# A decoder layer on one core: the expert dispatch moved from two stages of its own into the attention rounds

## The chip, the cores and the metric

The kernel runs on 1 core of a Trainium2 chip, as one launch. The metric is device time in microseconds (us) from one execution of the whole program; several executions are timed and their median is given. The core has five engines that work side by side and meet only at semaphores: TensorE (PE, with its weight loads PEld), VectorE (DVE), ScalarE (ACT), GpSimd (POOL) and SyncE (SP, which only issues transfers). All numbers are float32.

## The reference, cut to what matters

The layer is an RWKV-7 time mix, a cross-attention and a mixture of 8 experts, each followed by a normalisation. What the change touches is the last third: every one of the 32*256 = 8192 rows goes to the two experts with the largest router logits.

```
h  = layernorm(x  + rwkv7(x))                 # 32 batches of 256 rows, C = 256
h  = layernorm(h  + cross_attention(h, ctx))  # this h is "x2" in the kernel
logits = h @ moe_router                       # 8192 x 8
top2, expert_ids = top_k(logits, 2); weights = softmax(top2)
rows sorted by expert; per expert: (silu(x w13_gate) * (x w13_up)) @ w2
out = layernorm(h + sum over the two experts of weight * expert(h))
```

## The kernel before

The program is a row of stages, each a block in which every engine has its own instruction list, with a barrier between: `constants`, `project` (the projections of the time mix), `scan` (the recurrence, 256 steps), `attend` (the rest of the time mix, the cross-attention and the router), `dispatch`, `scatter`, `experts` and `finish` (the last normalisation).

**scan** also carries two side loads on SP's queue, in `others(i)`: a sixteenth of the expert weights `w13` (L757) and a sixteenth of a zero fill of `xs_d` (L758), the DRAM list of rows that the experts read. `xs_d` holds 136 tiles of 128 rows (`SLOTT` = 136): rows sorted by expert, each expert's part padded to whole tiles, each row 256 values, its row number and its weight (`RW` = 258).

**attend** is a software pipeline over 32 batches. Round j does the time mix's end for batch j, the first norm for batch j-1, scores and softmax for batch j-2, and for j-3 and j-4 the output projection, the second norm and the router. The same round is written out once for each engine, in `round_`, in a fixed order: PE's list turns x2 and the time mix's zz, then computes scores 0, values, the output projection, scores 1, the router (`times(c_p, x2_t, router, NE)`, L1168), and so on; DVE's list interleaves four times a max and a subtraction over one block of scores (`shift`, L1309 and L1313, from PSUM tile `sc_p` into `pr`) with the sums, norms and copies of the other batches; POOL multiplies the keys by a mask (`k_own`, L1406), makes zz in four steps (L1411 to L1418) and x1b (L1422). SP loads `o_in` (L1058), `x_in`, `ctx_in` and `bg_in`. ACT copies the router's logits of a batch into a table `logits` of 64 tiles by 8 experts (L1232). The first 4 and last 4 rounds are written out; the 28 between run in a loop of two rounds.

**dispatch** begins when all logits are there. On DVE, with a semaphore wait behind each step (helper `then`), it picks the two largest logits per row, makes masks, counts per tile and expert, prefix sums over the tiles, the place (`slots`) of each row in `xs_d` and a list of which expert each tile of `xs_d` belongs to (`pair_experts`). SP loads the experts' second weights `w2` meanwhile (L1471, four transfers of 1 MB).

**scatter** copies the rows: for each of 64 tiles SP loads x2 back from DRAM into two halves of a buffer (L1601), DVE fills in row numbers, weights and places (L1609 to L1612), and POOL sends both halves with two indirect transfers to the places in `xs_d` (L1625), 128 in all, in rounds of four buffers.

**experts** goes over the 136 tiles of `xs_d`: SP loads tile j (L1691) and its row numbers and weights (L1693) from row j*128, PE turns it and does the three products, POOL adds the result to x2 in DRAM by an indirect transfer that accumulates (L1780). PE reads which expert a tile belongs to from `pair_experts` (L1703), two tiles at a time.

What orders the work around the change is the text of these lists: each engine takes its own in order, and a wait holds back all that stands behind it.

Of the kernel before, what the change touches and what calls it, by code (L numbers as in the profile page):

```python
# [15 lines left out]
F32 = mybir.dt.float32  # L16
# [6 lines left out]
P = 128  # L23
# [18 lines left out]
RW = C + 2  # L42


def decoder_kernel(nc, d, out):

    ctx = ExitStack()
    with ctx:
# [6 lines left out]
        xs_d = dram("xs_d", (SLOTT * P, RW))  # L55
# [11 lines left out]
        s_xs0 = nc.alloc_semaphore("s_xs0")  # L67
# [7 lines left out]
        scan(nc, d, ident, nident, zero, coef_d, o_d, w13, xs_d, s_w13, s_xs0)  # L75
        logits = sb("logits", [P, NT, NE])
        mark = nc.snapshot_sems()
        attend(nc, d, ident, o_d, bg_d, x2_d, logits)
        reuse_semaphores(nc, mark)
        w2 = sb("w2", [P, NE * (MD // P), C])  # L80
        s_w2 = nc.alloc_semaphore("s_w2")
        slots = sb("slots", [P, 2, NT], U32)
        gates = sb("gates", [P, 2, NT])
        pair_experts = sb("pair_experts", [1, SLOTT // 2], I32)
        dispatch(nc, d, logits, slots, gates, pair_experts, w2, s_w2)
        scatter(nc, x2_d, slots, gates, ids, xs_d, s_xs0)
        experts(nc, ident, w13, w2, s_w13, s_w2, pair_experts, xs_d, x2_d)
# [597 lines left out]
def scan(nc, d, ident, nident, zero, coef_d, o_d, w13, xs_d, s_w13, s_xs0):  # L685
# [3 lines left out]
    with ctx:  # L689
# [28 lines left out]
        xs_v = xs_d.rearrange("(n p) c -> p n c", p=P)  # L718
        ZN = SLOTT // (NBK // 2)
        assert NE * CC == NBK // 2 and 0 < SLOTT - ZN * NBK // 2  # L720
# [28 lines left out]
        with nc.Block() as block:  # L749
            @block.sync  # L750
            def _(sp):
# [18 lines left out]
                sp.dma_start(xs_v[:, ZN * NBK // 2:], zero[:].unsqueeze(1).broadcast_to([P, SLOTT - ZN * NBK // 2, RW])).then_inc(s_xs0, 16)  # L770
# [161 lines left out]
def attend(nc, d, ident, o_d, bg_d, x2_d, logits):  # L932

    ctx = ExitStack()
    with ctx:
# [53 lines left out]
        lden_t = sb("lden_t", [P, CC * T])  # L989
# [5 lines left out]
        norms = {n: [sb(f"{n}_{k}", [P, TT, w]) for k, w in (("bn6", 6), ("mv", 2), ("lv", 1), ("rstd", 1))] for n in ("n1", "n2")}  # L995

# [10 lines left out]
        S = {n: nc.alloc_semaphore("a_" + n) for n in names.split()}  # L1007

# [17 lines left out]
        def rounds(eng, round_):  # L1026

            for j in range(4):
                round_(j, j % 2, True, j >= 1, j >= 2, j >= 3, j >= 4)
# [895 lines left out]
```

## Time and profile before

| | us |
|---|---|
| median of 3 timed runs | 3634.86 (3634.26 to 3638.37) |
| the profiled execution, its own time | 3634.21 |
| its span, first to last instruction | 3632.2 |
| project and constants, 0 to 471 | 471 |
| scan, 471 to 1736 | 1265 |
| attend, 1736 to 2563 | 827 |
| dispatch, 2563 to 2597 | 34 |
| scatter, 2597 to 2766 | 169 |
| experts with most of finish, 2766 to 3614 | 848 |

| engine | busy us | share |
|---|---|---|
| PE | 3150.7 | 87% |
| DVE | 2455.1 | 68% |
| POOL | 1930.7 | 53% |
| ACT | 964.7 | 27% |

The span is what the profile's times run over; what lies between it and the execution's own time (2.0 us) is outside all instructions. The shares are means over stages with quite different limits, so they say little by themselves: the stages are read one by one. In a row of the timeline the first number is the start, the second the busy time, then engine, line, operation and tile, and in brackets how long the engine had been idle before and what released it. A PE clock of 1.00 is 2.4 GHz and of 0.50 is 1.2 GHz.

### The profile page before, as it was taken

Reading aid. Unit: us, or ns where it says so; the run is one execution under the profiler, and the core shown is the slowest. Engines: PE = TensorE matmul, PEld = TensorE weight load, DVE = VectorE, ACT = ScalarE, POOL = GpSimd, SP = SyncE. Lnnn points to the kernel's source line nnn. Section 1 sums busy time; section 2 is a strip of 40 time slices with the busy share of each in tenths; the row PEclk is TensorE's granted clock in tenths of the full one; section 3 lists DMA queues with packets and bytes.
Section 4 is the critical chain, followed back from the end, with each engine's and each line's share of the span. In section 5 each row is a group of like instructions: output and inputs, shape, how many; then the busy total and the mean of one; then the engine's idle time right before and its main releaser. Section 6 shows DMA issues by size and latency. Waiting matters only on the chain. (4 is left out here: it accounts for less than half of the span.)

```text
span 3632.2 us, 48241 instructions
## 1 busy us (share of the span) xinstructions
PE 3150.7 (87%) x13336; PEld 1885.9 (52%) x13337; DVE 2455.1 (68%) x4161; ACT 964.7 (27%) x2103; POOL 1930.7 (53%) x1966
## 2 busy tenths in 40 slices
PE   7999969999999999999588988898104999999992
PEld 6888824444444444444355555555102666666661
DVE  5888879999999999999377777777311222322226
ACT  5888800000000000000255555555000111111111
POOL 4666678888888888888233333332374222222220
PEclk9999989999999999999799999999557999999996
DMA  3555531211211211211211222111473332323336
GB/s 119 182 171 170 173 112 61 93 58 58 78 58 58 95 58 58 78 58 53 75 57 50 60 60 57 54 55 33 134 208 104 45 46 45 45 45 45 46 45 195
DMA packets 264553, 299.31 MB, mean 82 GB/s; under 512 B 71616, under 2 KB 241984, under 8 KB 260416
## 3 DMA queue, kind: packets, MB, share of 16 engines
q1 hardware_dynamic: 217024, 238.90, 21.7%
q0 software_dynamic: 25728, 34.75, 5.7%
q10 hardware_dynamic: 21760, 25.17, 2.0%
q8 instruction: 19, 0.31, 0.0%
q14 instruction: 22, 0.18, 0.0%
HBM read 153.64 MB, written 145.10 MB: 82 GB/s over the span
## 5 line engine op out<-in xcount | busy, mean ns | idle before, releaser
L797 POOL TENSOR_TENSOR sc_z<-sc_ou,sc_coef 128x512 f32<-128x512 f32 x510 | 538.3, 1055 | 187.3 <-DVE sc_ou L813 187.3
L863 PE MATMUL sc_state<-sc_z,nident 128*128 128x512 f32 x1020 | 544.6, 616 | 40.8 <-POOL sc_z L797 40.1
L776 POOL TENSOR_TENSOR sc_x<-sc_coef 128x512 f32<-128x512 f32 x512 | 540.3, 1055 | 10.3 <-DMA sc_coef<-coef_d 10.3
L863 PE MATMUL sc_state<-sc_x,ident 128*128 128x512 f32 x1024 | 525.0, 595 | 19.1 <-POOL sc_x L776 18.9
L1780 POOL DMA_INDIRECT x_d<-e_y,e_to x136 | 211.2, 1553 | 596.4 <-ACT e_y L1761 574.6
L813 DVE TENSOR_REDUCE sc_ou<-sc_prod 128x64 f32<-128x1024 f32 x510 | 486.5, 954 | 17.5
L1795 DVE COPY e_h_t<-e_ht_p 128x512 f32<-128x512 f32 x136 | 94.0, 691 | 418.5 <-PE e_ht_p L1726 418.5
L863 PEld LDWEIGHTS sc_state<-sc_z,nident 128*128 128x128 f32 x1020 | 174.1, 188 | 359.0 <-POOL sc_z L797 290.8
L914 ACT COPY sc_ou<-sc_o_p 128x128 f32<-128x128 f32 x64 | 13.9, 269 | 1258.7 <-PE sc_o_p L868 1258.7
L846 DVE TENSOR_TENSOR sc_prod<-sc_state,sc_coef 128x1024 f32<-128x1024 f32 x256 | 312.7, 1221 | 48.9 <-DMA o_d<-sc_ou 16.2
L868 PEld LDWEIGHTS sc_o_p<-sc_r_prod,ident 128*128 128x128 f32 x1024 | 194.5, 190 | 212.3 <-issue 208.4
L1406 POOL TENSOR_TENSOR k_own<-k_t,own 128x480 f32<-128x480 f32 x64 | 62.2, 993 | 437.9 <-DVE k_t L1349 437.9
L868 PE MATMUL sc_o_p<-sc_r_prod,ident 128*128 128x256 f32 x1024 | 292.1, 379 | 0.4 <-issue 0.4
L1718 PE MATMUL e_gate_p<-w,e_x_t 128*128 x544 | 257.6, 596 | 1.8 <-DVE e_x_t L1790 1.8
L1733 PE MATMUL e_y_p<-w,e_h_t 128*128 x1088 | 257.5, 380 | 0.9 <-DVE e_h_t L1795 0.9
L1718 PE MATMUL e_up_p<-w,e_x_t 128*128 x544 | 256.0, 593 | 0.0
L1309 DVE TENSOR_REDUCE mx<-sc_p 128x8 f32<-128x960 f32 x128 | 147.5, 1152 | 146.8 <-PE sc_p L1098 146.6
L863 PEld LDWEIGHTS sc_state<-sc_x,ident 128*128 128x128 f32 x1024 | 194.7, 191 | 94.4 <-issue 47.6
L1713 PE MATMUL e_xt_p<-ident,e_x 128*128 128x128 f32 x272 | 52.2, 274 | 191.1 <-DMA e_x<-xs_d 191.1
L1733 PEld LDWEIGHTS e_y_p<-w,e_h_t 128*128 128x128 f32 x1088 | 196.2, 190 | 22.7 <-issue 1.7
L839 DVE TENSOR_TENSOR sc_prod<-sc_state,sc_coef 128x512 f32<-128x512 f32 x254 | 174.8, 688 | 43.3 <-PE sc_state L863 43.2
L1761 ACT ACTIVATE e_y<-e_y_p,e_to 128x256 f32<-128x256 f32 x136 | 64.4, 473 | 486.4 <-PE e_y_p L1733 479.4
(235 smaller groups left out, 5500.0 us busy)
## 6 DMA issues: line engine op xcount, KB each, us to landing
coef_d<-coef SPq DMA_DIRECT2D x64, 768.0 KB, 4.4
sc_coef<-coef_d SPq DMA_DIRECT2D x32, 1536.0 KB, 6.2
xs_d<-zero SPq DMA_DIRECT2D x17, 1032.0 KB, 11.3
e_x<-xs_d SPq DMA_DIRECT2D x136, 128.0 KB, 2.1
bg_in<-bg_d SPq DMA_DIRECT2D x32, 512.0 KB, 3.9
sx_row<-x_d SPq DMA_DIRECT2D x64, 256.0 KB, 3.2
x_in<-in_x_dram SPq DMA_DIRECT2D x32, 256.0 KB, 5.2
bg_d<-gate SPq DMA_DIRECT2D x64, 128.0 KB, 1.7
```

The costliest lines, as they stand in the source:

```text
L776: ins = pool.tensor_tensor(wide(x[:, r % 2, h]), by_i(coef[:, slot(r, V_)].rearrange("p (h f i) -> p h f i", h=HQ, f=2)[:, :, h]), by_j(co ...
L797: pool.tensor_tensor(wide(z[:, h]), by_i(ou[:, U_AT, :, h]), by_j(coef[:, slot(r, B_)]), ALU.mult).then_inc(z_ok[h], 1)
L813: return dve.tensor_reduce(dst, src, AX.X, ALU.add)
L839: dve.tensor_tensor(wide(prod[:, h, 1]), wide(state[h][:]), by_j(coef[:, slot(r, A_)]), ALU.mult).then_inc(a_ok[h], 1)
L846: dve.tensor_tensor(prod[:, h], state[h][:].unsqueeze(1).broadcast_to([P, 2, W]), by_j(two, 2 * HQ), ALU.mult).then_inc(prod_ok[h], 1)
L863: return pe.matmul(state[h][:], weights[:], src, start=start, stop=True, skip_group_check=True)
L868: last = pe.matmul(o_p[s][:, 0:TB // 2 * G], ident[:], r_prod[:, s, j].rearrange("p n f g -> p (n f g)"), start=j == 0, stop=j == D - 1)
L1309: dve.tensor_reduce(m, view, AX.X, ALU.max).then_inc(S["mx"], 1)
L1718: last = pe.matmul(bank[:], x_t[:, s, c], w13[:, bass.ds(e * (CC * 2 * MD) + (c * 2 + half) * MD, MD)], start=c == 0, stop=c == CC - 1)
L1733: last = pe.matmul(y_p[s][:, 0:C], h_t[:, s, m], w2[:, bass.ds(e * MC + m, 1)].rearrange("p o n -> p (o n)"), start=m == 0, stop=m == MC - 1)
L1780: pool.indirect_dma_start(x2_d, bass.IndirectOffsetOnAxis(to[:, m, 0:1], 0), y[:, s], None, compute_op=ALU.add).then_inc(added, 16)
L1795: dve.tensor_copy(h_t[:, s], ht_p[:]).then_inc(ht_ok, 1)
```

## The change

The zero fill of `xs_d` in scan goes, and so do the stages dispatch and scatter. Attend does their work, two batches (four tiles, `GT`) at a time:

- **Places.** Each expert has a fixed region of `CAP` = 8320 rows in `xs_d`, so a row's place is known as soon as the rows before it are counted. A running count `seen` is kept per partition; `ranks` on PE turns counts into places with two small matmuls per pair of batches.
- **DVE** gets three pieces, each a chain of small steps with a semaphore wait behind most: `choose_first` (7 steps, odd rounds, behind the reduction L1338), `choose_second` (10 steps, even rounds, behind L1326) and `list_rows` (7 steps, even rounds, behind L1338).
- **POOL** sends the 8 half tiles of a pair (`send`) at the head of its odd rounds, **SP** loads the four tiles of x2 twice over into `send_row` in its odd rounds, behind waits for the store of x2 and for the sends that used the buffer before. **ACT** copies the ranks and computes the weights' exponent.
- **At attend's start** SP issues the four loads of w2 and a small zero block behind the weight loads and ahead of the first `o_in`. Six rounds instead of four are written out ahead of the loop.
- **At attend's end** the last pair is chosen, ranked and sent, SP writes a zero block behind each expert's rows, and DVE makes `pair_experts` and a new table `tile_rows`, which has the first row of each tile.
- **experts** on SP reads `tile_rows` before each tile's load.

```diff
+CAP = B * T + P
+GT = 2 * TT
-        xs_d = dram("xs_d", (SLOTT * P, RW))
+        xs_d = dram("xs_d", (NE * CAP + P, RW))
...
                 def others(i):
                     sp.dma_start(w13[:, bass.ds(i * (2 * MD), 2 * MD)], w13_v[bass.ds(i * P, P)]).then_inc(s_w13, 16)
-                    sp.dma_start(xs_v[:, bass.ds(i * ZN, ZN)], zero[:].unsqueeze(1).broadcast_to([P, ZN, RW])).then_inc(s_xs0, 16)
...
+                for n in range(4):
+                    part = slice(n * (NE * MD // P // 4), (n + 1) * (NE * MD // P // 4))
+                    sp.dma_start(w2[:, part], w2_v[:, part]).then_inc(s_w2, 16)
+                sp.dma_start(xs_d[NE * CAP:], zero[:]).then_inc(padded_ok, 16)
                 sp.wait_ge(S["wld"], 16 * len(loads))
...
+                    if r and par == 1:
+                        wait(sp, "x2_st", (j - 3) * 16)
+                        for half in range(2):
+                            if not (isinstance(i, int) and i == 2):
+                                sp.wait_ge(sent[half], 64 * (i - 2))
+                            for t in range(TT):
+                                n = half * TT + t
+                                sp.dma_start(send_row[:, n, :, 0:C],
+                                             x2_d[bass.ds((j - 5) * T + n * P, P)].unsqueeze(1).broadcast_to([P, 2, C])).then_inc(row_ld, 16)
...
+                sp.wait_ge(end_ok, 1)
+                for e in range(NE):
+                    row = sp.value_load(end_row[0:1, e:e + 1], min_val=0, max_val=NE * CAP - P)
+                    sp.dma_start(xs_d[bass.ds(row, P)], zero[:]).then_inc(padded_ok, 16)
+                sp.wait_ge(padded_ok, 16 * (NE + 1))
...
+                def ranks(k):
+                    cols = c_p[:, GT * NE:2 * GT * NE]
+                    pe.wait_ge(chosen, (k + 1) * CHOSEN)
+                    pe.matmul(cols, before[:], both[:].rearrange("p n e -> p (n e)"), start=True, stop=False)
+                    return pe.matmul(cols, ones[:], seen[:, 0:GT].rearrange("p n e -> p (n e)"), start=False, stop=True)
...
-                        times(c_p, x2_t, router, NE).then_inc(S["lg"], 1)
+                        last = times(c_p, x2_t, router, NE)
+                        if m and par == 0:
+                            last = ranks(i - 3)
+                        last.then_inc(S["lg"], 1)
...
+                def choose_first(k):
+                    base = k * CHOSEN
+
+                    def then(n, ins):
+                        ins.then_inc(chosen, 1)
+                        dve.wait_ge(chosen, base + n)
+
+                    dve.wait_ge(S["lg_ok"], (k + 1) * 2)
+                    then(1, dve.tensor_tensor(seen[:, 0], seen[:, GT - 1], both[:, GT - 1], ALU.add))
+                    then(2, dve.tensor_reduce(top[:, 0], logits[:], AX.X, ALU.max))
+                    then(3, dve.tensor_tensor(eq[:], logits[:], per_tile(top[:, 0]), ALU.is_equal))
+                    then(4, dve.scalar_tensor_tensor(cand[:], eq[:], -float(NE), per_expert(e8_row[:]), ALU.mult, ALU.add))
+                    then(5, dve.tensor_reduce(idx[:, 0], cand[:], AX.X, ALU.min))
+                    then(6, dve.tensor_tensor(mask[:, :, 0], per_expert(e_row[:]), per_tile(idx[:, 0]), ALU.is_equal))
+                    then(7, dve.scalar_tensor_tensor(rest[:], mask[:, :, 0], -3e38, logits[:], ALU.mult, ALU.add))
...
+                    then(13, dve.tensor_tensor(both[:], mask[:, :, 0], mask[:, :, 1], ALU.add))
+                    for n in range(GT - 1):
+                        then(14 + n, dve.tensor_tensor(seen[:, n + 1], seen[:, n], both[:, n], ALU.add))
...
+                def list_rows(k):
...
+                    dve.wait_ge(rank_ok, k + 1)
+                    dve.wait_ge(row_ld, (k + 1) * (16 * GT))
+                    then(1, dve.tensor_tensor(own_rank[:], mask[:], rank[:, 0:GT].unsqueeze(2).broadcast_to([P, GT, 2, NE]), ALU.mult))
+                    then(2, dve.tensor_reduce(slot_f[:], own_rank[:], AX.X, ALU.add))
+                    dve.tensor_copy(send_at[:], slot_f[:]).then_inc(listed, 1)
+                    dve.wait_ge(ex_ok, k + 1)
+                    then(4, dve.tensor_scalar(den[:], ex[:], 1.0, None, ALU.add))
+                    then(5, dve.reciprocal(send_row[:, :, 0, C + 1], den[:]))
...
+                def send(k):
+
+                    pool.wait_ge(listed, (k + 1) * LISTED)
+                    pool.wait_ge(row_ld, (k + 1) * (16 * GT))
+                    pool.sem_inc(S["passed"], 1)
+                    for n in range(GT):
+                        for c in range(2):
+                            pool.indirect_dma_start(xs_d, bass.IndirectOffsetOnAxis(send_at[:, n, c:c + 1], 0),
+                                                    send_row[:, n, c], None).then_inc(sent[n // TT], 16)
...
+                    if m and par == 1:
+                        send(i - 3)
...
-def dispatch(nc, d, logits, slots, gates, pair_experts, w2, s_w2):
...
-def scatter(nc, x2_d, slots, gates, ids, xs_d, s_xs0):
...
-                    sp.dma_start(x[:, s], xs_d[bass.ds(j * P, P), 0:C]).then_inc(ld[s], 16)
+                    row = sp.value_load(tile_rows[0:1, bass.ds(j, 1)], min_val=0, max_val=NE * CAP)
+                    sp.dma_start(x[:, s], xs_d[bass.ds(row, P), 0:C]).then_inc(ld[s], 16)
```

DVE, the middle of an odd round of attend's loop, before (a_ss is the sum of squares of the time mix, mx and pr the max and the difference of a block of scores):

```order
L1338 TENSOR_REDUCE a_ss<-a_sq 128x32
...
L1309 TENSOR_REDUCE mx<-sc_p 128x8
L1313 TENSOR_TENSOR pr<-sc_p,mx 128x960
```

and now, with line numbers of the changed kernel (REGISTER_ALU computes the value that the next wait looks for):

```order
L1477 TENSOR_REDUCE a_ss<-a_sq 128x32
...
L1377 TENSOR_TENSOR m_seen<-m_seen,m_both 128x8
...
L1378 TENSOR_REDUCE m_top<-m_logits 128x4
L1374 REGISTER_ALU
L1379 TENSOR_TENSOR m_eq<-m_logits,m_top 128x32
...
L1383 SCALAR_TENSOR_TENSOR m_rest<-m_mask,m_logits 128x32
...
L1446 TENSOR_REDUCE mx<-sc_p 128x8
L1450 TENSOR_TENSOR pr<-sc_p,mx 128x960
```

The seven steps stand between the reduction and the third block of scores, so everything behind them in DVE's round is later by what they take; in even rounds `list_rows` stands at the same place.

POOL, from the end of an even round to the odd one's keys, before and now (zz is the time mix's product, x1b the sum that enters the second norm, k_own the masked keys):

```order
L1418 TENSOR_TENSOR zz<-zz,bg_in 128x512
L1422 TENSOR_TENSOR x1b<-x1,bo_row 128x512
L1012 ISA
L1406 TENSOR_TENSOR k_own<-k_t,own 128x480 x2
```

```order
L1623 TENSOR_TENSOR zz<-zz,bg_in 128x512
L1627 TENSOR_TENSOR x1b<-x1,bo_row 128x512
L1594 ISA
L1595 REGISTER_ALU
L1599 DMA xs_d<-m_send_row,m_send_at 66688x258 x8
L1043 ISA
L1611 TENSOR_TENSOR k_own<-k_t,own 128x480 x2
```

Eight indirect sends now stand between x1b and the keys, once in two rounds.

SP at attend's start, before and now (b_k is the last of the weight loads; o_in and bg_in are the first batch's inputs):

```order
L1050 DMA b_k<-in_L0_xattn_bk_dram 128x2x1
L1058 DMA o_in<-o_d 128x4x64 x2
L1066 DMA bg_in<-bg_d 128x2x512
```

```order
L1081 DMA b_k<-in_L0_xattn_bk_dram 128x2x1
L1085 DMA w2<-in_L0_ffn_moe_w2_dram 128x8x256 x4
L1086 DMA xs_d<-zero 128x258
L1094 DMA o_in<-o_d 128x4x64 x2
L1111 DMA bg_in<-bg_d 128x2x512
```

The four large loads stand between the last weight load and the first batch's input on the same queue.

## Rows read from the trace of the kernel before

**Rows 1.** Busy time by stage: attend, scatter, experts (columns in the first line)

```profile
core 0: us, PE busy (x) PEld busy (x) DVE busy (x) ACT busy (x) POOL busy (x), PEclk, DMA share, GB/s
1736.00:2563.00 827.00, 704.66 (x5216) 455.68 (x5216) 594.08 (x997) 440.85 (x897) 264.94 (x229) 0.96 0.19 55
...
2597.00:2766.00 169.00, 0.00 (x0) 0.00 (x0) 25.27 (x180) 0.21 (x1) 123.09 (x128) 0.50 0.67 196
2766.00:3614.00 848.00, 794.55 (x2992) 490.56 (x2992) 267.54 (x550) 153.97 (x298) 211.21 (x136) 0.97 0.33 56
```

**Rows 2.** Timeline of one round of attend's loop

```profile
2456.34 1.16 DVE L1309 TENSOR_REDUCE mx<-sc_p 128x8 f32<-128x960 f32 x1 [2.44 <-PE sc_p L1098]
...
2457.64 1.16 DVE L1313 TENSOR_TENSOR pr<-sc_p,mx 128x960 f32<-128x960 f32 x1
...
2461.13 1.16 DVE L1309 TENSOR_REDUCE mx<-sc_p 128x8 f32<-128x960 f32 x1 [1.73 <-PE sc_p L1098]
...
2469.49 1.93 POOL L1406 TENSOR_TENSOR k_own<-k_t,own 128x480 f32<-128x480 f32 x2 [13.77 <-DVE k_t L1349]
...
2472.49 0.68 DVE L1367 TENSOR_TENSOR zz<-oc,rs 128x512 f32<-128x512 f32 x1
...
2478.71 0.66 PE L1079 MATMUL a_p<-ident,zz 128*128 128x128 f32 x4 [0.54 <-POOL zz L1418]
...
2480.42 1.16 DVE L1309 TENSOR_REDUCE mx<-sc_p 128x8 f32<-128x960 f32 x1 [2.37 <-PE sc_p L1098]
```

**Rows 3.** Timeline around attend's end and the start of experts

```profile
2560.21 1.87 PE L1086 MATMUL c_p<-router,x_t 128*128 128x8 f32 x8 [0.68 <-ACT x_t L1223]
2562.12 0.17 ACT L1232 COPY logits<-c_p 128x16 f32<-128x16 f32 x1 [1.96 <-PE c_p L1086]
...
2765.77 0.36 SPq L1691 DMA_DIRECT2D e_x<-xs_d  x1
```

**Rows 4.** All of line L1625, the sends: ns min/median/max, then landing

```profile
L1625 POOL DMA_INDIRECT xs_d<-sx_row,sx_at x128: 956/960/1185, 2597.8 to 2761.0; - x128
...
DMA to landing us min/median/max: 2.5/3.6/5.0
```

**Rows 5.** Timeline of dispatch: two small steps and one wide one

```profile
2582.52 0.17 DVE L1539 CAST cnt_i<-d_cnt 128x8 int32<-128x8 f32 x1
2582.72 0.17 DVE L1540 TENSOR_SCALAR cnt_i<-cnt_i 128x8 int32<-128x8 int32 x1
...
2590.97 1.27 DVE L1560 TENSOR_REDUCE te<-past 1x136 f32<-1x1088 f32 x1
```

**Rows 6.** Line L1471, w2's four loads: issue ns, first and last start, landing

```profile
L1471 SPq DMA_DIRECT2D w<-in_L_ffn_moe_w_dram x4: 368/1066/2904, 2563.4 to 2566.0; - x4
...
DMA to landing us min/median/max: 5.6/9.4/11.9
```

**Rows 7.** Timeline of attend's start: last weight load issued, first input used

```profile
1741.54 0.47 SPq L1050 DMA_DIRECT2D b_k<-in_L_xattn_bk_dram  x1
...
1749.45 0.69 DVE L1320 TENSOR_REDUCE mu<-o_in 128x32 f32<-128x512 f32 x1 [11.78 <-DMA o_in<-o_d]
```

**Rows 8.** Line L846 in scan: what its engine waited for before it, us and times

```profile
  DMA o_d<-sc_ou: 16.2, 27
```

**Rows 9.** Line L1703 in experts: ns min/median/max of PE's load of a number

```profile
L1703 PEldq TENSOR_LOAD <-pair_experts x69: 297/382/573, 2768.1 to 3561.2; - x69
```

**Rows 10.** Timeline: the same two DVE operations with POOL busy, and with POOL idle

```profile
2451.53 1.78 DVE L1299 TENSOR_SCALAR x<-y,n_mv,n_rstd 128x256 f32<-128x256 f32 x2 [0.70 <-ACT n_rstd L1215]
...
2468.10 0.73 DVE L1299 TENSOR_SCALAR x<-y,n_mv,n_rstd 128x256 f32<-128x256 f32 x2
```

**Rows 11.** Line L1780 in experts, the accumulating indirect transfers: ns min/median/max

```profile
L1780 POOL DMA_INDIRECT x_d<-e_y,e_to x136: 1550/1554/1612, 2783.7 to 3568.0; - x136
```

**Rows 12.** Busy time in two stretches of 6 us early in attend

```profile
1796.00:1802.00 6.00, 2.68 (x20) 2.08 (x18) 1.20 (x3) 3.77 (x7) 5.08 (x5) 1.00 0.00 1
1802.00:1808.00 6.00, 5.96 (x44) 2.97 (x45) 2.91 (x3) 2.11 (x3) 1.22 (x1) 0.72 0.27 89
```

More of the change, by code:

```diff
@@ L74, in decoder_kernel @@
         reuse_semaphores(nc, mark)
-        scan(nc, d, ident, nident, zero, coef_d, o_d, w13, xs_d, s_w13, s_xs0)
-        logits = sb("logits", [P, NT, NE])
+        scan(nc, d, ident, nident, coef_d, o_d, w13, s_w13)
+        w2 = sb("w2", [P, NE * (MD // P), C])
+        pair_experts = sb("pair_experts", [1, SLOTT // 2], I32)
+        tile_rows = sb("tile_rows", [1, SLOTT], I32)
+        s_w2 = nc.alloc_semaphore("s_w2")
         mark = nc.snapshot_sems()
-        attend(nc, d, ident, o_d, bg_d, x2_d, logits)
+        attend(nc, d, ident, zero, ids, o_d, bg_d, x2_d, xs_d, w2, s_w2, pair_experts, tile_rows)
         reuse_semaphores(nc, mark)
[L80 to L87, printed above, removed]
+        experts(nc, ident, w13, w2, s_w13, s_w2, pair_experts, tile_rows, xs_d, x2_d)
         finish(nc, x2_d, out)
@@ L682, in _, with scan @@
                 batches(pool, rows)
-def scan(nc, d, ident, nident, zero, coef_d, o_d, w13, xs_d, s_w13, s_xs0):
+def scan(nc, d, ident, nident, coef_d, o_d, w13, s_w13):
     ctx = ExitStack()
@@ L929, in _, with attend @@
                     act.wait_ge(stored[s], 16 * (NBK // 2))
-def attend(nc, d, ident, o_d, bg_d, x2_d, logits):
+def attend(nc, d, ident, zero, ids, o_d, bg_d, x2_d, xs_d, w2, s_w2, pair_experts, tile_rows):
     ctx = ExitStack()
@@ L1192, in round_ @@
                         turn_probs(j - 2, 1, range(SG))
+                pe.wait_ge(m_const, 6)
                 rounds(pe, round_)
+                wait(pe, "lg_ok", B)
+                ranks(NG - 1)
+                pe.wait_ge(ended, 1)
+                pe.matmul(c_p[:, 2 * GT * NE:(2 * GT + 1) * NE], ones[:], seen[:, GT], start=True, stop=True).then_inc(ranked, 1)
             @block.scalar
@@ L1338, in round_ @@
                         dve.tensor_reduce(ss[:], heads(sq[:]), AX.X, ALU.add).then_inc(S["ss"], 1)
+                    if m and par == 0:
+                        list_rows(i - 3)
+                    if r and par == 1:
+                        choose_first(i - 2)
                     if b:
@@ L1378, in _, with then @@
                 rounds(dve, round_)
+                choose_second(NG - 1)
+                dve.tensor_tensor(seen[:, GT], seen[:, GT - 1], both[:, GT - 1], ALU.add).then_inc(ended, 1)
+                list_rows(NG - 1)
+                dve.tensor_copy(end_row[:], rank[0:1, GT]).then_inc(end_ok, 1)
+                count = [0]
+                def then(ins):
+                    ins.then_inc(table, 1)
+                    count[0] += 1
+                    dve.wait_ge(table, count[0])
+                wide = [1, SLOTT, NE]
@@ L1380, in _ @@
+                then(dve.tensor_copy(pair_experts[:], te_pair[:]))
             @block.gpsimd
             def _(pool):
+                pool.iota(e_int[:], pattern=[[1, NE]], base=0, channel_multiplier=0).then_inc(m_const, 1)
+                pool.iota(j_int[:], pattern=[[P, SLOTT]], base=0, channel_multiplier=0).then_inc(m_const, 1)
+                pool.memset(ones[:], 1.0)
+                pool.memset(before[:], 1.0).then_inc(S["own"], 1)
+                pool.wait_ge(S["own"], 1)
+                pool.affine_select(out=before[:], in_=before[:], compare_op=ALU.is_gt, fill=0.0, base=0,
+                                   pattern=[[1, P]], channel_multiplier=-1).then_inc(m_const, 1)
@@ L1382, in _ @@
                 pool.memset(own[:], 1.0).then_inc(S["own"], 1)
-                pool.wait_ge(S["own"], 1)
+                pool.wait_ge(S["own"], 2)
                 for half in range(2):
@@ L1631, in experts @@
-def experts(nc, ident, w13, w2, s_w13, s_w2, pair_experts, xs_d, x2_d):
+                send(NG - 1)
+                for half in range(2):
+                    pool.wait_ge(sent[half], 64 * NG)
+def experts(nc, ident, w13, w2, s_w13, s_w2, pair_experts, tile_rows, xs_d, x2_d):
     ctx = ExitStack()
```

317 lines of the change are left out of this document (123 added, 194 removed).

## The prediction, made before the changed kernel was run

> **What bounds the kernel now.** I read the busy time by stage first, because the shares of the whole span mix stages with different limits. In attend PE works 705 of 827 us, in experts 795 of 848, and in scatter not at all: there POOL is busy 123 of 169 us, with 128 instructions and nothing else [rows 1]. So the two stages between attend and experts are time in which the main engine stands still. The timeline at their edges gives their length: the last logits are copied by 2562.12 + 0.17 = 2562.3, and experts issues its first load at 2765.8 [rows 3], **203.5 us** later.
>
> Then I read what sets the length of a round in attend, since that is where the work goes. A round runs from one first block of scores on DVE to the next, 2456.34 to 2480.42: **24.1 us** [rows 2]. DVE waits for PE in only two places that matter, 2.4 us before the first block and 1.73 us before the second [rows 2]. The first of these is no free room: DVE makes zz (2472.49), POOL's four steps follow, PE turns zz, having waited for POOL until 2478.71, and only then computes the scores that DVE takes at 2480.42 [rows 2]. So from the second block to zz DVE is the chain, and from zz to the first block of the next round POOL and PE are; what delays DVE between the second block and zz makes the round longer by just that. The 1.73 us are real room, because those scores come from PE's own list. POOL has most room: 13.77 us of waiting before its keys [rows 2].
>
> **The change, part by part.** Durations are from the profiled execution, whose own time was 3634.2 us; the median of the three runs is 3634.9, so a forecast from the one holds for the other to 0.7 us.
>
> *Removed: 203.5 us.* What is left at attend's end for the last pair of batches is a chain. The three DVE pieces are 24 steps. A small step comes 0.20 us after the one before, for 0.17 us of work [rows 5], so 4.8 us. PE makes three small products for ranks and totals; the router's four took 1.87 us there [rows 3], so 1.4. ACT copies twice, 0.17 each [rows 3]. With hand-overs that is 7 us. Then POOL sends eight half tiles: 128 sends began between 2597.8 and 2761.0 [rows 4], one every 1.285 us, so the last begins 9.0 us after the first, and experts began 4.8 us after the last one's start (landing 3.6 [rows 4] and a barrier). SP then reads a number before its first load, 0.38 us by PE's row for the same instruction [rows 9]. Together 21.2 us. Beside the sends run DVE's tables, some 30 small steps and four wide ones of 1.27 [rows 5], 11 us against 12.6 for the sends to land, and SP's eight zero blocks, each a number and an issue (0.38 [rows 9] + 0.36 [rows 3]), 6 us and a landing: both are covered, though the tables only just. Saved: 203.5 - 21.2 = **182.3 us**. If each send took 1.55 us, as the accumulating ones do [rows 11], and each step 0.31 (below), the tail would be 29 us; with no hand-overs 18. Ends: 174.5 and 185.5.
>
> *Added in attend's rounds.* `choose_first` (7 steps, odd rounds) and `list_rows` (7 steps, even rounds) stand between the second block and zz, so they cost their whole length: 1.4 us each at 0.20 a step. `choose_second` (10 steps, 2.0 us) stands ahead of the second block, where DVE waits 1.73 us anyway, and costs 0.3. That is 3.1 us for a pair of batches. The last odd round's choice is in the tail above and the drain rounds have idle DVE time, so I count 14 pairs: **43 us**. Lower end: only the 0.17 us of work in each step and `choose_second` hidden, 2.4 x 14 = 33. Upper end: inside attend's loop a waiting step can start later; pr begins 0.14 us after mx ends at 2457.50 [rows 2], which would make a step 0.31 and a pair 5.7, so 80. I take the dispatch row's 0.20, because it is the nearest: the same engine, small tiles, the same wait behind each step.
>
> *Sends and loads in the rounds.* Eight sends of 1.285 us are 10.3 us on POOL, once in two rounds, behind x1b. POOL is free from 2469.49 - 13.77 = 2455.7, and the keys need only be done when zz comes at 2473.2, so with their 1.93 us they may start at 2471.2 [rows 2]. That is room for 15.5 us, and 16.9 with the 1.4 us by which DVE's part has moved: covered, also at 1.55 us a send. If it were not covered, zz would be late, and with it PE's turn and the next first block. SP's four row loads stand behind two waits, for the store of x2 and the earlier sends, with `bg_in` queued behind them; `bg_in` waits for zz in any case. Its next `o_in` comes after that, so I count nothing. PE's two small products and ACT's two small steps fall in even rounds, where DVE is later by `list_rows` anyway: nothing.
>
> *Attend's start.* The four loads of w2 go out ahead of the first `o_in`. SP had its weight loads out at 1742.0, and DVE had the first input at 1749.45, after 11.78 us of waiting [rows 7]. In dispatch the four were issued from 2563.4 to 2566.0 and took up to 11.9 us to land [rows 6], so 14.5 us in all, on the same 16 engines. Now they would be done at 1756.5 and the input lands about 1 us behind them: **+8 us**. Ends: 0, if the small load slips past, and 14.5.
>
> *Scan without its zero fill.* DVE waits in scan for the store of o_d, 16.2 us in 27 places [rows 8]; the fill is issued once for two stores, so it can't be the cause of 27 waits. I count nothing; the bound is a gain of 16.
>
> *Experts.* A tile takes about 6.2 us (848 over 136) [rows 1], and SP's load of a tile is issued when the tile two before it is turned. The new read of a number, 0.38 [rows 9], is covered by that lead.
>
> Sum: 3634.2 - 182.3 + 43 + 8 = **3503 us**. All lower ends together give 3482, all upper ends 3554.
>
> **Rivals.** *Sends slowed beside DVE.* DVE's two normalisations take 1.78 us with POOL at work and 0.73 with POOL idle [rows 10], 2.4 times as long. If the sends suffered the same, one would take 2.34 us and come every 2.67, so eight would take 21.3 us against room for 16.9: 4.4 us later in each of 15 odd rounds, 66 us, and 11 more for the eight of the tail: **3580**. Against it: 128 sends beside 180 DVE instructions never took more than 1.185 us, and in the median 0.960 [rows 1, 4].
>
> *Slower: a send holds POOL until its rows have landed.* Then one comes every 3.6 + 0.33 us, eight take 31.4, and each odd round is 14.5 us longer, 218 us for 15, and the tail by 21: **3742**. It decides from 3.1 us between sends: then eight take 24.8, 7.9 more than the room, and 15 times that with 8 x 1.8 for the tail is all the 131 us that the rest saves. For it: in attend DVE is busier (594 of 827 us) than in scatter (25 of 169) [rows 1]. Against it: in scatter the sends did not wait for each other's landing [rows 4]. The Trainium skill has a rule that would bring this about (SBUF — State Buffer, "SBUF: two separate sides" and the part on the bandwidth pool behind it): a transfer whose descriptors GpSimd writes is shut out while VectorE holds the port that they share, and one of about 620 ns took about 3100. By that figure, an estimate, eight sends at 3.1 + 0.33 us would take 27.4 and the time would be about 3680. The rows on the normalisation agree that there is such a port [rows 10]; those on the sends show none of it [rows 4], but DVE's copies there were very short, so the rule keeps a small chance.
>
> *PE's clock falls.* Early in attend, after 6 us in which PE worked 2.68, the granted clock was 0.72 for the next 6 [rows 12], so some 3.4 us at 1.2 GHz and 1.7 us of PE's work lost. If each of 28 longer rounds had such a dip: 47 us and **3550**. Against it: the rounds keep PE busy much more than that, 705 of 827 us over the stage [rows 1], and the pieces lengthen a round by only 1.4 to 1.7 us.
>
> *Scan gains.* If the fill did cause the 16.2 us: **3487**.
>
> **How the numbers follow.** The forecast as worked out: 0.77; slowed sends 0.08; the clock 0.06; scan 0.05; slower 0.04. The range leaves out the two send cases and the far ends of the sum, and takes in the rest: 3480 to 3556. A change of 0.2%, 7 us, is about what a measurement here can tell from none. All but the one rival are faster by far more; 0.01 is left for an accident of terms that meets zero. Faster 0.95, within 0.01, slower 0.04.
>
> **What would show it.** Right: no stage without PE between attend and experts, some 21 us from the last logits to the first tile's load; rounds of about 25.5 us in the loop, odd and even alike; the keys on POOL still waiting for DVE in odd rounds; the first `o_in` used about 8 us later; scan as long as before. Wrong: small steps in the loop at 0.3 us or more, sends above 2 us in attend, zz waiting for POOL's queue, a granted clock below 1.00 in the loop, or a longer tile in experts.

## The result, and the profile after

| | us |
|---|---|
| before, median of 4 runs | 3636.09 (3634.26 to 3638.37) |
| after, median of 4 runs | 3511.66 (3510.22 to 3512.69) |
| ratio, with its 95% interval | 0.9657 (0.964 to 0.9674) |
| forecast | 3503 (3480 to 3556) |

The change made the kernel faster by 124 us; the forecast lies 133 below the same median, and its terms make 131. The span of the profiled execution is 3510.4 us, its own time 3511.97.

Busy time by stage of the changed kernel: attend with its tail, then experts over as many us as in [rows 1].

```profile
core 0: us, PE busy (x) PEld busy (x) DVE busy (x) ACT busy (x) POOL busy (x), PEclk, DMA share, GB/s
1736.00:2644.00 908.00, 717.34 (x5282) 465.15 (x5282) 670.04 (x1415) 445.70 (x930) 390.46 (x362) 0.95 0.31 93
2644.00:3492.00 848.00, 794.26 (x2992) 490.68 (x2992) 267.79 (x550) 153.71 (x298) 212.01 (x136) 0.97 0.33 56
```

From attend's start to experts' start were 1030 us (1736 to 2766), now 908; experts is as long as it was. PE does nearly the same work there (705 and 717 us); what has gone is the stretch in which it stood still.

A group of instructions from the page, on which the prediction had placed a zero (columns: busy us and mean ns of one, then idle time ahead of them, what ended most of it, and for how many us):

```profile
L839 DVE TENSOR_TENSOR sc_prod<-sc_state,sc_coef 128x1024 f32<-128x1024 f32 x256 | 312.8, 1222 | 48.9 <-DMA o_d<-sc_ou 16.5
```

Scan's wait for the store of o_d is 16.5 us, against 16.2 [rows 8], though the zero fill is gone.

DVE and POOL in one even and one odd round of the loop (timeline; the rows that the text below speaks of):

```profile
2190.61 0.68 DVE L1510 TENSOR_TENSOR zz<-oc,rs 128x512 f32<-128x512 f32 x1
...
2200.98 0.68 DVE L1463 SCALAR_TENSOR_TENSOR oc<-mu,o_in 128x512 f32<-128x512 f32 x1
...
2203.68 1.16 DVE L1446 TENSOR_REDUCE mx<-sc_p 128x8 f32<-128x960 f32 x1
...
2207.74 0.65 DVE L1477 TENSOR_REDUCE a_ss<-a_sq 128x32 f32<-128x512 f32 x1
...
2209.54 1.16 DVE L1446 TENSOR_REDUCE mx<-sc_p 128x8 f32<-128x960 f32 x1
...
2216.29 0.68 DVE L1510 TENSOR_TENSOR zz<-oc,rs 128x512 f32<-128x512 f32 x1
...
2223.83 0.99 POOL L1599 DMA_INDIRECT xs_d<-m_send_row,m_send_at  x1 [0.15 <-issue]
...
2232.73 0.96 POOL L1599 DMA_INDIRECT xs_d<-m_send_row,m_send_at  x1 [0.30 <-issue]
2233.07 0.65 DVE L1477 TENSOR_REDUCE a_ss<-a_sq 128x32 f32<-128x512 f32 x1
...
2235.26 1.16 DVE L1446 TENSOR_REDUCE mx<-sc_p 128x8 f32<-128x960 f32 x1
...
2239.02 1.93 POOL L1611 TENSOR_TENSOR k_own<-k_t,own 128x480 f32<-128x480 f32 x2 [5.33 <-DVE k_t L1492]
...
2242.02 0.68 DVE L1510 TENSOR_TENSOR zz<-oc,rs 128x512 f32<-128x512 f32 x1
...
2242.78 1.27 POOL L1616 TENSOR_TENSOR zz<-zz,gw_row 128x512 f32<-128x512 f32 x1 [1.83 <-DVE zz L1510]
```

The rows of the kernel before with which the pieces are compared (its second block begins at 2461.13 [rows 2]):

```profile
2458.72 0.68 DVE L1326 SCALAR_TENSOR_TENSOR oc<-mu,o_in 128x512 f32<-128x512 f32 x1
...
2465.19 0.65 DVE L1338 TENSOR_REDUCE a_ss<-a_sq 128x32 f32<-128x512 f32 x1
2465.76 1.15 DVE L1309 TENSOR_REDUCE mx<-sc_p 128x8 f32<-128x960 f32 x1
```

From one zz to the next are 25.68 and 25.73 us, against 24.1 [rows 2]. The three pieces can be read off: from `oc` to the second block of the even round 2.70 us, where it was 2.41 in the kernel before (choose_second costs 0.29); from a_ss to the third block 1.80 in the even and 2.19 in the odd round, where it was 0.57 (list_rows 1.23, choose_first 1.62). The eight sends run from 2223.83 to 2233.69, and the keys behind them still wait 5.33 us for DVE (`k_t`).

All the sends, over the whole program (ns min/median/max, first and last start):

```profile
L1599 POOL DMA_INDIRECT xs_d<-m_send_row,m_send_at x128: 954/960/1477, 1915.4 to 2637.2; - x128
```

Timeline of attend's start:

```profile
1736.65 0.39 SPq L1081 DMA_DIRECT2D w_o<-in_L_attn_W_o_dram  x1
...
1742.49 7.35 SPq L1085 DMA_DIRECT2D w<-in_L_ffn_moe_w_dram  x4
1749.88 2.92 SPq L1086 DMA_DIRECT2D xs_d<-zero  x1
1752.92 1.77 SPq L1094 DMA_DIRECT2D o_in<-o_d  x2
...
1760.44 0.69 DVE L1457 TENSOR_REDUCE mu<-o_in 128x32 f32<-128x512 f32 x1 [21.74 <-DMA o_in<-o_d]
```

The first input is used 11.0 us later than in [rows 7]; 0.4 of it is scan's, 10.6 attend's own. SP spent 10.3 us on issuing five transfers.

Timeline of the tail, from the last logits to experts' first load:

```profile
2620.40 0.17 ACT L1304 COPY m_logits<-c_p 128x16 f32<-128x16 f32 x1 [1.97 <-PE c_p L1136]
...
2628.10 0.95 POOL L1599 DMA_INDIRECT xs_d<-m_send_row,m_send_at  x1 [8.11 <-DVE m_send_row L1418]
...
2628.31 9.05 SPq L1117 DMA_DIRECT2D xs_d<-zero  x8
...
2637.16 0.96 POOL L1599 DMA_INDIRECT xs_d<-m_send_row,m_send_at  x1 [0.30 <-issue]
...
2644.26 0.37 SPq L1695 DMA_DIRECT2D e_x<-xs_d  x1
```

These are 23.7 us where 203.5 were [rows 3]: 7.5 to the first send, 9.1 from the first to the last, 7.1 from there to the load.

### The profile page after: what moved, and what is told of

Its sections match the earlier page's. It is cut to its first block and busy times, and to the rows that moved or that the text cites. A ratio compares the mean times of both kernels' runs of the same rounds, so it can differ in the third digit from the quotient of the medians.

```text
span 3510.4 us, 48963 instructions
## 1 busy us (share of the span) xinstructions
PE 3159.6 (90%) x13398; PEld 1894.8 (54%) x13399; DVE 2479.9 (71%) x4326; ACT 969.9 (28%) x2134; POOL 1933.1 (55%) x1967
## 5 line engine op out<-in xcount | busy, mean ns | idle before, releaser
L839 DVE TENSOR_TENSOR sc_prod<-sc_state,sc_coef 128x1024 f32<-128x1024 f32 x256 | 312.8, 1222 | 48.9 <-DMA o_d<-sc_ou 16.5
L1806 DVE TENSOR_TENSOR e_h<-e_up_p,e_h 128x512 f32<-128x512 f32 x136 | 94.1, 692 | 142.5 <-PE e_up_p L1722 142.5
```

The costliest lines, as they stand in the source:

```text
L839: dve.tensor_tensor(prod[:, h], state[h][:].unsqueeze(1).broadcast_to([P, 2, W]), by_j(two, 2 * HQ), ALU.mult).then_inc(prod_ok[h], 1)
```

## The experiments

The forecast held; what was open was which of its covers are real and what the 58 us that attend grew by are made of. All kernels below start from the changed one; "after" is its 3511.7 us. The kernel before, timed again beside the three groups of runs, had medians of 3633.3, 3632.8 and 3631.5 us, where it had 3636.1 beside the changed kernel; so a difference from "after" is sure to some 5 us only, and each is held against its trace.

**w2 later.** (In written-out rounds of SP's list, behind `bg_in`.)

```diff
-                for n in range(4):
-                    part = ...
-                    sp.dma_start(w2[:, part], w2_v[:, part]).then_inc(s_w2, 16)
-                sp.dma_start(xs_d[NE * CAP:], zero[:]).then_inc(padded_ok, 16)
...
+                    if isinstance(j, int) and 1 <= j <= 4:
+                        part = slice((j - 1) * (NE * MD // P // 4), j * (NE * MD // P // 4))
+                        sp.dma_start(w2[:, part], w2_v[:, part]).then_inc(s_w2, 16)
+                    if isinstance(j, int) and j == 5:
+                        sp.dma_start(xs_d[NE * CAP:], zero[:]).then_inc(padded_ok, 16)
```

> The four loads of w2 leave attend's start and go out one each in rounds 1 to 4, behind bg_in; the small zero block goes out in round 5. My theory (the issue of those five transfers is what makes the first input late): the first use of o_in comes about 13 us after attend's first weight load, as before the change, and not 24; the time falls by 10 to 11 us, to about 3501. Rival (w2's four megabytes only collide later with the inputs of rounds 2 to 5, or hold up SP's list there): the start is early again, but rounds 1 to 5 are longer by as much, and the time stays at about 3511.

Measured: 3501.21 (3500.59 to 3501.91), 10.5 us less. Its timeline at the start:

```profile
1738.70 0.39 SPq L1081 DMA_DIRECT2D w_o<-in_L_attn_W_o_dram  x1
...
1747.66 0.92 SPq L1090 DMA_DIRECT2D o_in<-o_d  x2
...
1751.04 0.69 DVE L1458 TENSOR_REDUCE mu<-o_in 128x32 f32<-128x512 f32 x1 [10.29 <-DMA o_in<-o_d]
```

From the first weight load to the first use are 12.3 us, in the changed kernel 23.8 (1736.65 to 1760.44). So the loss at the start goes with the place of these five transfers in SP's list, and spread over later rounds they cost nothing that can be seen: from the first zz to the last are 786.0 us, in the changed kernel 786.5. One to a round, each load of w2 holds SP for 0.37 to 0.47 us, where the four together held it for 7.35. The run does not part the issue from the traffic, since it moves both; how they share the delay is read from the trace in the next section.

**The DVE pieces moved**, `choose_first` alone, `list_rows` alone, and both, to behind `mu`:

```diff
                     if g:
...
                         dve.tensor_reduce(mu[:], src, AX.X, ALU.add).then_inc(S["mu"], 1)
+                    if m and par == 1 and j_not_last(j):
+                        list_rows(i - 3)
+                    if m and par == 0:
+                        choose_first(i - 3)
...
-                    if m and par == 0:
+                    if m and par == 0 and not j_not_last(j + 1):
                         list_rows(i - 3)
-                    if r and par == 1:
-                        choose_first(i - 2)
```

> Only choose_first is moved: from between the second and third block of scores in odd rounds to the start of the next even round, behind mu, where DVE waits 2.4 us for its first block. My theory (the 1.62 us that its steps take in the trace lie on the chain from the second block to zz, and the wait behind mu is room): odd rounds fall from 25.7 to about 24.1, the time by 14 x 1.62 = 23 us to about 3489, and DVE's wait for the first block of even rounds falls from 2.4 to about 0.7. Rival (the rounds are longer because of the sends and row loads beside them): the time stays at 3511. Second rival (DVE's small steps slow POOL's zz and x1b, or make the first block late): half of the gain or less, 3500 or more.

> Only list_rows is moved: from between the second and third block in even rounds to the start of the next odd round, behind mu; the last one in the drain stays where it is. My theory: its 1.23 us leave the chain, the time falls by 14 x 1.23 = 17 us to about 3494; POOL's sends then start when list_rows is done, about when x1b is done, and still end ahead of the keys. Rival (rounds lengthened by the transfers): 3511. Second rival (the sends start later, or POOL's zz is slowed, and the keys are late): 3500 or more.

> Both pieces moved, choose_first behind mu in even rounds and list_rows behind mu in odd ones. My theory: rounds of 24.3 us as against 24.1 before the change and 25.7 with it, and the time falls by about 40 us to 3472. Rival (transfers beside the rounds): 3511. Second rival (the room behind mu is not free): between 3485 and 3505.

Measured, with the time from zz to zz over an even and an odd round in the loop (51.42 us in the changed kernel, 48.22 in the one before):

| moved | time us | gained, expected | gained | two rounds |
|---|---|---|---|---|
| choose_first | 3495.01 (3494.47 to 3496.63) | 23 | 16.7 | 50.33 |
| list_rows | 3492.74 (3491.32 to 3497.25) | 17 | 18.9 | 50.17 |
| both | 3477.51 (3475.81 to 3481.80) | 40 | 34.2 | 49.00 |

So the pieces were indeed on the chain, and most of their price is a price of their place. `list_rows` came off whole (1.25 us of two rounds, from a length of 1.23). `choose_first` did not: two rounds are 0.8 us longer than before, 0.3 of which is `choose_second`. The timeline of the version with both shows why (POOL and DVE behind mu, first in an odd, then in an even round):

```profile
2209.10 1.26 POOL L1629 TENSOR_TENSOR zz<-zz,bg_in 128x512 f32<-128x512 f32 x1
2209.69 0.76 DVE L1411 TENSOR_TENSOR m_own_rank<-m_mask,m_rank 128x64 f32<-128x64 f32 x1
2210.33 1.26 POOL L1633 TENSOR_TENSOR x1b<-x,bo_row 128x512 f32<-128x512 f32 x1
...
2210.74 0.88 DVE L1413 CAST m_send_at<-m_slot_f 128x8 uint32<-128x8 f32 x1
...
2233.18 1.27 POOL L1629 TENSOR_TENSOR zz<-zz,bg_in 128x512 f32<-128x512 f32 x1
2233.77 0.71 DVE L1377 TENSOR_TENSOR m_seen<-m_seen,m_both 128x8 f32<-128x8 f32 x1
2234.41 1.27 POOL L1633 TENSOR_TENSOR x1b<-x,bo_row 128x512 f32<-128x512 f32 x1
2234.51 0.19 DVE L1378 TENSOR_REDUCE m_top<-m_logits 128x4 f32<-128x32 f32 x1
2234.73 0.99 DVE L1379 TENSOR_TENSOR m_eq<-m_logits,m_top 128x32 f32<-128x32 f32 x1
```

In the old place m_seen took 0.16 and m_eq 0.19 in the median. Here m_seen ends at 2234.48, 0.03 behind POOL's last step of zz (2233.18 + 1.27 = 2234.45), and m_eq at 2235.72, 0.04 behind x1b (2235.68); m_own_rank ends 0.09 behind zz and the cast 0.03 behind x1b. The two reductions run while POOL works and take 0.19 and 0.22. Over the 11 pairs of the loop the means are 0.75, 0.99, 0.76 and 0.89 for these four steps and 0.19 and 0.22 for the reductions. So a step of two inputs, or a cast, waits for the end of POOL's operation, and a reduction does not. The Trainium skill says just this (SBUF — State Buffer, "Who interferes with whom"): a VectorE instruction with two SBUF inputs contends with a GpSimd instruction that reads SBUF, a copy or cast can too, whichever issues second waits for the whole of the other, and a `tensor_reduce` never contends on this chip. The trace agrees, with the four ends above.

**Both together, and one step taken out of the stretch beside POOL:**

```diff
+                    if r and par == 1:
+                        choose_first(i - 2, 1)
                     if m and par == 0:
                         choose_second(i - 3)
```

> w2 later and both DVE pieces moved, together. The two gains lie in different stretches and should add: 3477.5 - 10.4 = 3467. If w2's transfers in rounds 1 to 4 and the earlier rounds disturb each other, 3472 or more.

> As the one before, and the first of choose_first's steps (the running count) goes out of the stretch behind mu to odd rounds ahead of the second block, where DVE still waits 1.7 us. Behind mu two of the seven steps took 0.71 and 0.99 us in place of 0.17 and 0.19, ending when POOL's last step of zz and its x1b ended. My theory (a two-input step of DVE waits for POOL's running operation; with one fewer, the next takes the gap between zz and x1b, and the chain is done about 0.5 us sooner): even rounds fall from 24.9 to 24.4 and the time by 7 us to about 3460. Rival (the steps wait for x1b's end whichever comes first): no change, 3467.

Measured: 3464.82 (3462.95 to 3465.98) and 3460.81 (3459.47 to 3465.40). The gains of w2 and of the pieces add (46.8, of 44.6 worked out from the single ones). The step's removal brought 4.0 of the 7 us expected, with ranges that overlap; the rounds say more, with even ones of 24.67 in most places where they were 24.90. Here is why it is not more; in an even round of this version:

```profile
2213.02 1.27 POOL L1634 TENSOR_TENSOR zz<-zz,bg_in 128x512 f32<-128x512 f32 x1
...
2213.81 0.52 DVE L1382 TENSOR_TENSOR m_eq<-m_logits,m_top 128x32 f32<-128x32 f32 x1
2214.24 1.27 POOL L1638 TENSOR_TENSOR x1b<-x,bo_row 128x512 f32<-128x512 f32 x1
2214.37 1.19 DVE L1383 SCALAR_TENSOR_TENSOR m_cand<-m_eq,m_e_row 128x32 f32<-128x32 f32 x1
```

m_eq does take the gap between zz and x1b, as expected, but the step behind it has two inputs as well and now waits for x1b's end. My theory named the first wait and not the next one.

**More sends.** 12 and 16 for a pair in place of 8; the added ones go to a second list that nobody reads (the edit for 12; for 16 it is `c < 2`):

```diff
                             pool.indirect_dma_start(xs_d, ... send_row[:, n, c], None).then_inc(sent[n // TT], 16)
+                            if c < 1:
+                                pool.indirect_dma_start(xs2_d, ... send_row[:, n, c], None).then_inc(sent[n // TT], 16)
```

> The changed kernel with every first send of a tile made a second time, into a second DRAM list that nobody reads: 12 sends for a pair of batches in place of 8, 5.1 us more on POOL in odd rounds. My theory (sends are covered as long as POOL's keys are done when zz comes, for which the trace leaves 5.33 us of waiting before the keys and 1.83 behind them, and as long as bg_in and o_in, which stand behind the sends in SP's list, land in time, for which some 5 us are left): rounds stay at 25.7 us, and only the tail is longer by 5 us: about 3517. Rival (each send costs the rounds something, by its traffic or by holding DVE or POOL): 14 x 4 sends cost some 0.3 us each or more, 3530 or above.

> Every send made twice, 16 for a pair, 10.2 us more on POOL in odd rounds: past the room. If POOL's queue sets the limit, the keys are 10.2 - 7.2 = 3.0 us late in 14 odd rounds and the tail is 10 us longer: 3511.7 + 42 + 10 = 3564. If SP's list sets it (row loads wait for the sends, bg_in stands behind them and is needed 2245.55 in a round where it is now issued at 2237.52), zz is some 4.7 us late: 3511.7 + 66 + 10 = 3588. If neither holds anything up: 3522.

Measured: 3559.21 and 3635.97, one run each: 47.5 and 124.3 us more. My expectation fell: four more sends were not covered. Odd rounds took 28.5 us with 12 sends and 34 with 16, even ones still 25.7. With 16 none of the three times I had named came out: an odd round is some 8.5 us longer, where the case of SP's list had 4.7, and the tail 22 where all had 10. Waits of the kernel with 12 sends in its loop, 1890 to 2520 (us in total, times, longest):

```profile
DVE mu L1458 <- DMA o_in<-o_d: 22.5, 11, 2.6
...
POOL zz L1625 <- DMA bg_in<-bg_d: 18.7, 11, 2.2
```

The changed kernel has neither. It is not the rival either: POOL and DVE wait for `bg_in` and `o_in`. SP issues these behind the row loads of the next pair, and the row loads wait for the sends: already in the changed kernel they hold SP from 2230.70 to 2237.32, and `bg_in` goes out at 2237.52. So the row loads were moved in SP's list, behind `o_in` of the even round, with two more rounds written out ahead of the loop:

```diff
+                    if m and par == 0:
+                        rows(j, i)
                     if a:
                         wait(sp, "y1", j - 1)
...
-                    if r and par == 1:
-                        wait(sp, "x2_st", (j - 3) * 16)
...
```

> Again 12 sends for a pair, but the four row loads, with their wait for the sends, stand in SP's list behind o_in of the even round and no longer ahead of bg_in of the odd one (two more rounds are written out ahead of the loop for it). With 12 sends and the old place the time was 3559, odd rounds took 28.5 us, POOL waited 18.7 us in 11 places for bg_in and DVE 22.5 us in 11 places for o_in. My theory, formed from that run (the sends themselves are covered by POOL's room; what they lengthened was SP's wait, and with it bg_in and o_in behind it): rounds fall back to 25.7, and the time to the 3517 first expected, the tail's 5 us above the changed kernel. Rival (the traffic or the issue of the added sends holds the rounds): it stays near 3559.

> 16 sends for a pair with the row loads in the same later place. With SP's list out of the way POOL's queue is the limit: the sends end 10.2 us later than with 8, 7.2 us of that is room, so the keys are 3.0 us late in 14 odd rounds and the tail is 10 us longer: about 3564, with POOL no longer waiting for DVE ahead of the keys. Rival (traffic): near the 3636 of 16 sends in the old place. If POOL's queue does not hold either: 3522.

Measured: 3519.85 and 3589.89, one run each. With 12 sends the rounds are back at 25.7 and the two waits gone; from the first zz to the last are 785.4 us, in the changed kernel 786.5. The 8 us that remain are the tail's: from the last logits to experts' first load are 37.0 us in place of 23.7, 13.3 more and not 5, less some 6 us by which the stretches ahead of it are shorter. That shows the cause in the rounds: 12 sends are free on POOL, and were dear only through what is queued behind the wait for them. In the tail nothing covers them. With 16 the keys are the limit, as expected, but odd rounds are mostly 4.4 to 5.3 us longer and not 3.0; the timeline of one of them, and the windows of 6 us that follow:

```profile
2212.34 0.68 DVE L1515 TENSOR_TENSOR zz<-oc,rs 128x512 f32<-128x512 f32 x1
...
2214.26 1.94 POOL L1619 TENSOR_TENSOR k_own<-k_t,own 128x480 f32<-128x480 f32 x2
2216.15 1.26 POOL L1624 TENSOR_TENSOR zz<-zz,gw_row 128x512 f32<-128x512 f32 x1
```

```profile
2216.00:2222.00 6.00, 2.04 (x14) 1.49 (x15) 3.50 (x3) 1.42 (x3) 5.68 (x6) 0.87 0.48 141
2222.00:2228.00 6.00, 6.00 (x41) 2.48 (x40) 3.09 (x6) 1.85 (x3) 0.75 (x1) 0.56 0.37 131
```

zz starts on POOL 3.05 us late (2216.15, where it would have been 0.76 after DVE's zz at 2212.34). PE then works 2.04 of 6 us, and its granted clock in the next 6 is 0.56, nearly all at 1.2 GHz: a product of scores takes 1.97 us there and 1.08 at 2208.08, and zz's turn ahead of it 1.11 where it took 0.66. From zz to the next first block are 12.4 us in place of 7.9: the 3.05 and 1.4 of PE's. The tail is 21 us longer, not 10.

**All of it**, with the row loads behind `o_in` and 8 sends:

> w2 later, both DVE pieces moved, the running count's step in odd rounds, and the row loads behind o_in of the even round; 8 sends. In the version without the last step even rounds took 24.67 or 24.90 us, and in one of the longer ones zz waited 0.38 us for bg_in and mu 0.92 for o_in. My theory (SP's list, with the sends 1 us later than in the changed kernel, is what makes the longer ones): all even rounds 24.67, and 3457 to 3460, 0 to 3 us below the version without it. Rival (the row loads in the new place delay a_x_in or ctx_in): above 3461.

Measured: 3460.33 (3456.98 to 3463.73; against before 0.9522, 0.9509 to 0.9535). Even rounds are 24.7 throughout, as expected, but the time cannot be told from the 3460.8 without it: its first zz came 4.7 us later in the profiled execution, and the runs spread over 7 us. Inconclusive, and so no claim is made for that step. These two versions are the fastest of the case, 51 us below the changed kernel and 171 below the one before.

## Why the prediction was right, point by point

The sum came out 9 us low, by these terms of the profiled execution (they make 9.5; what lies outside the span is 0.4 less than before):

| term | forecast us | measured us |
|---|---|---|
| removed, less the tail that is left | -182.3 (203.5 - 21.2) | -179.8 (203.5 - 23.7) |
| rounds, from the first zz to the last | +43 | +42.9 (743.6 to 786.5) |
| attend's start | +8 | +11.0, with 0.4 of scan's end |
| from the last zz to the last logits | 0 | +4.4 (65.7 to 70.1) |
| scan, experts | 0, 0 | 0.4 (in the start's 11.0), -0.3 |

The three misses of any size (the tail, the start, the drain) lie on one side, so none hid another.

*Removed.* The mechanism held; the term left in its place, the tail, was mis-sized by 2.5 us. Its first two parts were right to half a us (7 and 9.0, measured 7.5 and 9.1). Its last part, "experts began 4.8 us after the last one's start" and 0.4 for the read of a number, measured 7.1. SP and POOL reach the barrier at attend's end at these times (source L1077, third column):

```profile
L1077 SPq COMPARE_BRANCH  x1: 38/38/38, 2640.0 to 2640.0; - x1
...
L1077 POOLq COMPARE_BRANCH  x1: 38/38/38, 2640.8 to 2640.8; - x1
```

SP comes there when its zero blocks have landed, POOL when its sends have, and POOL is last: so the zero blocks are covered, though by 0.8 us only. POOL's sends take 3.6 us from the last one's start, where they took 2.7 in scatter (2760.96 to 2763.7); the barrier opens 1.7 later, where it took 2.0. Then stands a term that the prediction left out: a second barrier, which frees attend's semaphores (`reuse_semaphores`), 0.9 us. The kernel before has it too, but ahead of dispatch, inside the 203.5 us. The read of a number and the issue take the last 0.8. The two ends given for the tail, 29 and 18 us, do not come out of the terms beside them, which make about 28 and 20.7; the forecast rests on neither.

*Rounds.* The price of 3.1 us for a pair measured 3.14 (0.29, 1.62 and 1.23). The step of 0.20 was a little short where every step waits for the one before (0.22 to 0.23) and long for `list_rows`, some of whose steps do not. That the stretch behind the second block is no room was shown by moving two pieces out of it; that the 1.73 us ahead of it are, by `choose_second`, which takes 2.0 us there and costs 0.29.

*Sends.* Covered, as forecast, and as fast as in scatter (0.960 us in the median, [rows 4]). But the cover was named wrongly: "covered, also at 1.55 us a send", from POOL's room of 16.9 us. POOL's room is real (5.33 + 1.83 us were left), yet SP's list gives way first: 5.1 us more of sends cost an odd round 2.8, so some 2.3 were free there. For that list the text had said "so I count nothing", looking at what stands behind the wait at 8 sends only: that these 2.3 us were there was luck. The rival "slower" would, as an estimate from these runs, have decided from about 2.5 us between sends and not from 3.1: 15 x (8 x 2.5 - 10.2 - 2.3) + 8 x (2.5 - 1.27) = 122 us, which is the whole gain.

*Start.* Mis-sized by 2.6 of its 8 us, inside its ends (0 and 14.5). The mechanism held: the input comes just behind w2. The last of the four loads, issued at 1747.0, landed 11.8 us later, at 1758.8, so the four took 16.3 us where I had 14.5, and the first use came 1.6 us behind that where I had 1. What I had not counted is the issue: four transfers that hold SP for up to 3.33 us each, 7.35 in all, and 2.92 more for the zero block. It sent `o_in` out 7.3 us later than before (1752.92, before 1745.62); its landing then took 7.0 us, where its later half took 3.3 before, and that is the other 3.7 of the 11.0.

*The drain.* "The drain rounds have idle DVE time, so I count 14 pairs": 0.8 us of the 4.4 are a piece on the chain all the same. The other 3.6 arise where PE's granted clock is lower, in the last round of the loop and at 2600 (the changed kernel, then the one before; columns as in the windows above):

```profile
2546.00:2552.00 6.00, 5.34 (x17) 3.64 (x18) 5.09 (x11) 3.46 (x5) 2.72 (x3) 0.72 0.65 205
2596.00:2602.00 6.00, 3.43 (x23) 2.72 (x25) 4.26 (x18) 3.88 (x8) 0.00 (x0) 0.81 0.00 0
```

```profile
2492.00:2498.00 6.00, 6.00 (x32) 4.39 (x31) 5.93 (x13) 4.08 (x8) 2.58 (x3) 1.00 0.00 0
...
2536.00:2542.00 6.00, 4.12 (x23) 2.67 (x20) 4.74 (x9) 3.35 (x6) 0.00 (x0) 1.00 0.00 0
```

They are no fixed price of the change: in the version with w2 later, whose drain is the same code, the last round of the loop shows 1.00 and the stretch took 66.1 us in place of 70.1 (its tail took 25.3 in place of 23.7). What sets where the clock falls there stays open.

*Scan and experts.* Both zeros held: the wait for o_d did not go with the fill, and the read of a number ahead of each tile's load is covered; from experts' first load to the end of the span were 866.4 us and are 866.1.

*The rivals.* Sends slowed beside DVE: the longest of 128 took 1.48 us; no. PE's clock in the loop: 1.00 from 1900 to 2546, with PE busy 551 of 646 us, and below it only in the last round (above); no, at 8 sends. With 16 it appears as the rival had it. A send that holds POOL until it has landed: the next begins 0.30 us behind the one before; no. The Trainium skill's figure of about 3100 ns for a transfer whose descriptors GpSimd writes beside a VectorE copy (SBUF — State Buffer, "A bandwidth-pool intuition that's wrong") is not seen in any of these runs, whose longest send took 1.48 us.

## What to carry to other kernels

A stage in which the main engine stands still can be hidden in one that keeps it busy at the price of what is added to the busy stage's chain: read which wait of a round is room and which is the chain's own hand-over, and put the added steps into the room. Ask of an added wait not only how long the waiting engine has, but how long everything queued behind it has: here POOL had 7 us to spare and SP's list 2. And small DVE steps cost 0.2 us beside an idle POOL, but up to 1.2 beside one that works through tiles of 128x512, unless they are reductions.

## What the runs showed of the hardware that I had not expected

- A small DVE step with two inputs takes up to 1.19 us while POOL works on 128x512, and ends within 0.1 us of POOL's end; a reduction of such a tile takes 0.19 meanwhile.
- Issuing loads one behind the other can hold the issuing engine: the four of w2 kept SP for 7.35 us at attend's start and the small zero block behind them for 2.92, where each of the twelve before took less than 0.5. It is not the size of a load alone: one to a round, the same four took 0.37 to 0.47 each.
- After PE had worked 2.04 of 6 us, the granted clock of the next 6 was 0.56; a delay of 3.0 us then cost a round 4.4 or more.
